# A graph attention layer on one core: the adjacency's loads from tile 4 on move from SyncE's DMA queue to ScalarE's

### Which function is being tuned?

```python
# x is (4096, 256) float32, adj is (4096, 4096) int32 of zeros and ones
h = x @ W.T
src = h @ a1
dst = h @ a2
e = leaky_relu(src[:, None] + dst[None, :], negative_slope=0.2)
e = where(adj == 0, -9e15, e)
attention = softmax(e, axis=1)
x = layernorm(x + attention @ h, axis=-1)
```

### Which lines change?

SyncE keeps the loads of tiles 0 to 3. The loads of tiles 4 to 31 are issued from ScalarE's program: in pass t of its loop, behind `high_flipped(t - 1)` and ahead of `high(t)`, it issues the load of tile t + 3, and in pass 2 that of tile 4 ahead of it. The waits on `lo_done` and `flip_done` go with the load. SyncE's queue keeps the turns, the loads of x and the stores.

```diff
@@ SyncE
             def load(t):
-                r = t % NS
-                if t >= NS:
-                    sp.wait_ge(lo_done, t - NS + 1)
-                    sp.wait_ge(flip_done, FH * (t - NS + 1))
-                sp.dma_start(e32[:, r, :].bitcast(i32), adj_v[t]).then_inc(adj_in[r], 16)
+                sp.dma_start(e32[:, t, :].bitcast(i32), adj_v[t]).then_inc(adj_in[t], 16)
...
             for t in range(NT):
                 turn_hi(t)
                 turn_lo(t)
-                if t + NS < NT:
-                    load(t + NS)
                 if t >= 5:
                     store(t - 5)
@@ ScalarE
+            def load(t):
+                act.wait_ge(lo_done, t - NS + 1)
+                act.wait_ge(flip_done, FH * (t - NS + 1))
+                act.dma_start(e32[:, t % NS, :].bitcast(i32), adj_v[t]).then_inc(adj_in[t % NS], 16)
...
                     scaled(t - 3)
                 expo(t)
                 high_flipped(t - 1)
+                if t == 2:
+                    load(NS)
+                if t - 1 + NS < NT:
+                    load(t - 1 + NS)
                 high(t)
```

### What did one profiled run look like?

The page is one execution under the profiler, slowest core; times in us unless marked ns, Lnnn a source line. Parts: engine busy times, 40 slices in busy tenths (PEclk is TensorE's granted clock), DMA queues, the critical chain, the costliest instruction groups (busy, mean ns, idle before and its releaser), DMA issues.

```text
span 482.3 us, 9448 instructions
## 1 busy us (share of the span) xinstructions
PE 447.1 (93%) x3860; PEld 402.7 (84%) x3860; DVE 419.9 (87%) x403; ACT 391.9 (81%) x267; POOL 361.8 (75%) x269
## 2 busy tenths in 40 slices
PE   5978986799999999999999999999999999999992
PEld 5867775589899999988999999888899899989982
DVE  4955679999999999999999999999999999994430
ACT  2937649499999999998999999998899899989210
POOL 0020014999799999998999999989998899997044
PEclk9997998999999999999999999999999999999997
DMA  8990334699999999999999999999999999988510
GB/s 248 404 425 19 66 109 131 174 257 275 268 288 269 275 280 272 244 259 275 280 285 285 284 275 274 265 264 281 293 282 263 266 279 279 281 147 174 110 34 33
DMA packets 152170, 114.18 MB, mean 237 GB/s; under 512 B 135360, under 2 KB 148032, under 8 KB 148032
## 3 DMA queue, kind: packets, MB, share of 16 engines
q1 hardware_dynamic: 151440, 113.52, 90.3%
q10 hardware_dynamic: 688, 0.07, 0.1%
HBM read 75.83 MB, written 4.19 MB: 166 GB/s over the span
## 4 chain that ended last, share of the span: by engine, by line
SPq 40%; ACT 17%; POOL 14%; issue 13%; PE 8%; DVE 3%; DMA 3%; POOLq 0%; ACTq 0%; DVEq 0%
SPq L207 26%; SPq L213 9%; PE ps L593 5%; ACT e L348 5%; ACT e L356 5%; POOL rstd L287 5%; POOL o_sb L292 3%; ACT rows L367 3%; SPq L193 2%; DMA xr<-in_x_dram 2%; DVE e L452 2%; POOL rden L275 2%; ACT eT L376 2%; SPq L218 2%; SPq L198 1%
## 5 line engine op out<-in xcount | busy, mean ns | idle before, releaser
L452 DVE CUSTOM_DVE_ANT_0 e<-mask,d_row 128x4096 f32<-128x4096 bf16 x32 | 151.8, 4744 | 1.0
L647 PE MATMUL ps<-h_hi,eT 128*128 128x256 f16 x512 | 139.6, 273 | 0.0
L649 PE MATMUL ps<-h_hi,eT 128*128 128x256 f16 x512 | 139.6, 273 | 0.0
L648 PE MATMUL ps<-h_lo,eT 128*128 128x256 f16 x512 | 139.6, 273 | 0.0
L356 ACT ACTIVATE e<-e,ebias 128x4096 f32<-128x4096 f32 x32 | 119.5, 3735 | 7.3 <-POOL ebias L265 7.3
L348 ACT ACTIVATE e<-e,s_col 128x4096 f32<-128x4096 f32 x32 | 119.7, 3742 | 4.4 <-DVE wmax L452 4.4
L287 POOL TENSOR_TENSOR rstd<-veps,powers 128x1 f32<-128x1 f32 x32 | 122.1, 3815 | 0.0
L637 PE MATMUL ps<-h_hi,eT 128*128 128x256 f16 x512 | 113.5, 273 | 3.8 <-DMA eT<-rows 3.8
L638 PE MATMUL ps<-h_lo,eT 128*128 128x256 f16 x512 | 113.5, 272 | 0.0
L275 POOL TENSOR_TENSOR rden<-dsum,powers 128x1 f32<-128x1 f32 x32 | 107.2, 3350 | 2.7
L376 ACT CAST eT<-ps 128x1024 f16<-128x1024 f32 x64 | 62.1, 1032 | 31.5 <-PE ps L624 31.5
(11 more groups left out here) (69 smaller groups left out, 476.8 us busy)
## 6 DMA issues: line engine op xcount, KB each, us to landing
e<-in_adj_dram SPq DMA_DIRECT2D x32, 2048.0 KB, 9.1
eT<-in_x_dram SPq DMA_DIRECT2D x8, 512.0 KB, 8.8
xr<-in_x_dram SPq DMA_DIRECT2D x32, 128.0 KB, 8.5
out_dram<-o_sb SPq DMA_DIRECT2D x32, 128.0 KB, 8.4
eT<-rows SPq DMA_TRANSPOSE x64, 5.2
w_sb<-in_L_gnn_W_dram SPq DMA_DIRECT2D x1, 256.0 KB, 3.7
ident<-in_identity_dram ACTq DMA_DIRECT2D x1, 64.0 KB, 6.1
a<-in_L_gnn_a_dram ACTq DMA_DIRECT2D x2, 1.0 KB, 4.8
```

The source lines that it names most:

```text
L452: nc.vector.tensor_tensor_reduce(out=e32[:, t % NS, :], in0=mask[:], in1=d_row[:], scale=1.0, scalar=-3e38, op0=ALU.add, op1=ALU.max, accu ...
L647: nc.tensor.matmul(sums, hiT[:, j, :], h_hi[:, j, :], start=False, stop=False)
L648: nc.tensor.matmul(sums, hiT[:, j, :], h_lo[:, j, :], start=False, stop=False)
L649: last = nc.tensor.matmul(sums, loT[:, j, :], h_hi[:, j, :], start=False, stop=(j == NT - 1))
```

### How fast was the old version?

| | before |
|---|---|
| median of 3 runs | 486.82 us (484.17 to 488.19) |
| the profiled execution's own time | 484.11 us |
| its span | 482.3 us |
| PE busy | 447.1 us (93%) |
| DVE busy | 419.9 us (87%) |
| ACT busy | 391.9 us (81%) |
| POOL busy | 361.8 us (75%) |

### Did it help?

Run time went up by 3.3%.

The changed kernel takes 502.7 us (median of 4, 500.5 to 505.14), the kernel before 486.97 us (484.17 to 488.19, 4 runs of the same chip). The ratio is 1.0333, 95% interval 1.0267 to 1.0399: slower by some 16 us. The profiled executions differ as much: 498.7 us of span against 482.3 us. Medians here are over all executions of a kernel, but a ratio leaves out those more than 1.5% above its fastest, so where the times scatter the two can differ.

The account below looks back on a forecast made before the run. TensorE was taken to set the steady pace, VectorE close behind. From 486.8 us, 17.0 for late tile 4, 1 for ScalarE's issues and 1 for lower clock, less 3 given back, made 502.8; predicted 503 us, range 496 to 511.

Parts of the forecast that it names:

- Nothing waits for the adjacency in the steady part, and an earlier load gives back at most 3.3 us: Steady part, 110 to 420 us: VectorE's mask waits only 2.1 us in all; the gain is capped by PE's 3.3 idle us.
- ScalarE has room for one more issue per tile: Steady part: about 0.7 us free per tile roughly holds one issue of about half a microsecond; 1 us added for the whole.
- Tile 4 arrives at 105.3 us, since its load stands behind ScalarE's casts, and everything shifts by 17.0 us: Head: load waits for tile 1's casts to end at 96.36 us; mask and flipped casts shift 17.0 us, holding TensorE.
- That clock: Head, after TensorE's idle stretch: a lower clock adds 1 us, an estimate.
- The shift reaches the end, as TensorE is full from there on: From the head to the kernel's end: TensorE has no slack, so the 17.0 us shift stays in the total.
- the head was set too high: First tiles: 17.0 us for the late tile 4 plus 1 us for the lower clock, 18 us lost.
- the steady part too low: Steady part: 3 us given back by earlier loads, less 1 us for ScalarE's issues, 2 us gained.

### Why the number held, and two of its steps did not

**The main cause.** The changed kernel took 502.7 us and not 487.0 because TensorE stood still twice, once in the first tiles and once in the steady part, and by the trace the one cost about as much as the other. The first is the late tile 4. Its load went out at 88.26 us instead of 68.12, and VectorE waited 8.07 us for it, with the casts that TensorE needs behind it in its program. A transposing DMA beside it took 14.7 us to land instead of 4.3 and held TensorE some 2.7 us more. From 66 to 110 us the changed kernel ran 99 matmuls (10.7 us) fewer. With all loads left on SyncE's queue and only tile 4's put behind the turns of tile 1, the kernel took 499.7 us against 487.5. The second comes of the second queue in the steady part: a load and a transposing DMA on two queues now and then both stall (18.2 and 18.9 us to land between 304 and 327 us, 10.3 us of matmuls lost). With tile 4's load put back and tiles 5 to 31 on ScalarE's queue the kernel took 500.9 us; with tiles 8 to 31 on ScalarE's queue it took 500.7 us, and with plain copies in place of the transposing DMAs besides, 483.8 against 484.4 us. Whether that is the transposing itself, or that the copies load the DMA engines less, is open. The two do not add up neatly: with tiles 4 and 5 alone moved the kernel lost 6.9 us (494.3 us), with tiles 5 to 31 alone 13.5, with the late tile on one queue 12.2, while the changed kernel as a whole lost 15.7.

**Nothing waits for the adjacency in the steady part, and an earlier load gives back at most 3.3 us.** Right but for the stall: outside the second hole the changed kernel gained about 3.9 us by its count of matmuls, a little over the 3.3, and from 330 to 410 us PE was busy 80.00 us against 78.74 before. That the earlier load gave this is not shown: two kernels with all loads of the steady part on SyncE's queue differ by as much (2777 and 2808 matmuls from 110 to 420 us).

**ScalarE has room for one more issue per tile.** Right, with less cost than the 1 us set down: an issue took 0.33 us of its sequencer, beside the running activation, and no idle time of ScalarE ended with it.

**Tile 4 arrives at 105.3 us, since its load stands behind ScalarE's casts, and everything shifts by 17.0 us.** That the load would be late and the casts behind it held, the reason and the size did not. The load left at 88.26 us, not 96.4. What it stood behind was the wait of the exponential of tile 2, which began at 88.10 us, and not the casts, which ran from 91.81 us: they had been handed to the engine and were not done. The mask shifted by 7.6 us, not 17.0. That PE nevertheless lost 10.7 us from 66 to 110 us is 8.0 us of more idle time (busy 27.54 us against 35.51) and 2.7 us of fewer matmuls in the busy time. The lower clock behind the hole is most of that: the 16 matmuls behind the wait took 3.60 us, at full clock 1.91, and from 104 to 107 us 16 ran where 30 fit. That clock was set down at 1 us.

**The shift reaches the end, as TensorE is full from there on.** Right: with tiles 4 and 5 alone moved, 2808 matmuls ran from 110 to 420 us, against 2802 before, so nothing was caught up.

**Missing altogether: what the transposing DMAs on SyncE's queue do beside loads on another.** The prediction has no term for it. The second hole, and the 14.7 us of the turn in the first, come from there. That the predicted 503 us met the measured 502.7 is luck. Two errors cancelled: the head was set too high by about 7 us (18 against 10.7) and the steady part too low by about 8 (2 gained against 10.3 - 3.9 = 6.4 lost). The Trainium skill, "DMA: Bandwidth & Descriptors", section "Issuing engines are not separate DMA queues", says that DMAs of all issuers run on the same 16 engines and interleave, and that a second issuer saves only sequencer time. The traces agree that nothing was won in transfer: a load landed in 9.7 us from ScalarE's queue and in 9.1 us from SyncE's (medians, 110 to 440 us). They go further, as the second issuer here cost time: 500.9 us against 487.5 with tile 4's load in its old place.

### What carries over to other kernels?

When a load moves to another engine's program, ask first when its issue can run there in the first tiles: the order of the waits in the head, not the steady state, set about half of this loss. When it moves to another queue, ask what it was in line with: one queue kept the 2 MB loads behind the short turns, two queues let them share packet by packet, and the small packets lose. Whether the gain could be had without the loss, by holding the load on the second queue back until the turns have landed, no run here shows. Look at the spread of the times as well as at the median: with tiles 8 to 31 on the second queue the repeats lay 16 us apart (493.7 to 510.2 us), against 4 us before, and their holes came at differing places.

### What did the hardware show that was not expected?

- A DMA issue in ScalarE's program ran ahead of casts that stand before it: issued at 88.26 us, casts from 91.81 us. It did not run ahead of the exponential's wait for GpSimd, which ended at 88.10 us.
- Two queues on the same DMA engines took turns by packet, though the packets differ in size: 179 packets (0.05 MB) of the transposing DMA's queue beside 177 packets (2.64 MB) of the loads' in 7 us.
- A 2 MB load on one queue and transposing DMAs on another stalled together, at 81 GB/s for 11 us in one kernel and 189 GB/s for 10 us in another. The traces of all three kernels with whole 2 MB loads on the second queue through the steady part and transposing DMAs on the first show it (tiles 4 to 31, 5 to 31 or 8 to 31 moved). Those of the three with the steady loads on SyncE's queue do not (nothing moved, tile 4 late, tiles 4 and 5 alone moved), nor does the one with plain copies in place of the transposing DMAs, whose longest wait was 3.0 us. With the loads cut into packets of 4 KB the waits stayed (10.5 us the longest). Why the engines stand still was not found.
- PE's granted clock was 0.50 from 95 to 107 us in the changed kernel, the lower of its two levels (1.2 and 2.4 GHz), after it had stood idle since 90.9 us; it was full again from 107 us, once it had run without a gap from 102.67 us.
